# Weights of a head pair in eleven transfers, and another order of all four computing engines

**Profile.** One profiled execution on the slowest core, in us unless ns is written; L12 is line 12 of the kernel. 1 busy time (PEld: TensorE's weight loads), 2 busy tenths in 40 slices (PEclk: granted clock), 3 DMA queues, 4 the chain that ended last, 5 costly groups with the idle time before them and its releaser, 6 DMA issues.

```text
span 691.4 us, 20794 instructions; the slowest of 8 cores (670.0 to 691.4 us)
## 1 busy us (share of the span) xinstructions
PE 614.9 (89%) x8578; PEld 518.8 (75%) x8578; DVE 539.4 (78%) x1229; ACT 447.4 (65%) x971; POOL 372.4 (54%) x678
## 2 busy tenths in 40 slices
PE   8988684769999999999988998999978988999998
PEld 7777563557887788778867886788767867888897
DVE  3657998878789989999998999499976776792452
ACT  3238866778568867985897588657965355436262
POOL 2020346885488478867875887368746883400000
PEclk9998786788789999999999999699997997999999
DMA  8603040022001300220022004000020003000000
GB/s 235 230 1 84 1 155 2 1 84 72 1 2 51 121 2 2 101 72 1 3 101 71 3 1 158 14 1 3 16 71 2 2 7 134 2 1 3 2 0 16
DMA packets 9342, 31.63 MB, mean 46 GB/s; under 512 B 800, under 2 KB 3616, under 8 KB 9120
## 3 DMA queue, kind: packets, MB, share of 16 engines
q1 hardware_dynamic: 9248, 30.32, 13.4%
HBM read 30.05 MB, written 0.26 MB: 44 GB/s over the span
## 4 chain that ended last, share of the span: by engine, by line
PE 48%; POOL 22%; DVE 13%; issue 7%; ACT 7%; DVEq 0%; POOLq 0%; ACTq 0%
PE bank L737 37%; POOL LZ L2770 10%; POOL LT L2767 10%; PE bank L211 4%; PE bank L615 3%; DVE acc L2002 3%; PE bank L829 3%; ACT Ztf L1407 2%; DVE LA L2151 2%; PE bank L838 2%; DVE X L1999 1%; ACT acc L1407 1%; DVE Pd L2117 1%; POOL kdec L2710 1%; DVE Rs L2002 1%
## 5 line engine op out<-in xcount | busy, mean ns | idle before, releaser
L2002 DVE SCALAR_TENSOR_TENSOR acc<-bank,vc,acc 128x255 f32<-128x255 f32 (+2 forms) x432 | 176.0, 471 | 14.7 <-ACT acc L1407 14.7
L2770 POOL TENSOR_TENSOR LZ<-LZ,LT 128x120 f32<-128x120 f32 (+26 forms) x217 | 105.4, 486 | 17.0
L1999 DVE TENSOR_TENSOR X<-KQ,Fl 128x640 f32<-128x640 f32 x128 | 110.4, 887 | 1.0 <-ACT Fl L1408 0.9
L2767 POOL TENSOR_TENSOR LT<-LA,LZ 128x120 f32<-128x120 f32 (+26 forms) x217 | 102.1, 470 | 15.9
L737 PE MATMUL bank<-xT,WK 128*128 128x256 f32 x320 | 86.0, 419 | 11.1 <-DVE acc L2002 9.3
L1407 ACT ACTIVATE Us<-bank 128x128 f32<-128x128 f32 x128 | 34.5, 277 | 86.0 <-PE bank L737 84.7
L737 PE MATMUL bank<-X 128*32 128x20 f32 (+3 forms) x4096 | 78.8, 210 | 7.7 <-issue 6.5
L737 PEld LDWEIGHTS bank<-X 128*32 128x32 f32 x4096 | 66.6, 115 | 24.3 <-issue 19.0
L737 PEld LDWEIGHTS bank<-xT,WK 128*128 128x128 f32 x320 | 64.4, 210 | 26.4 <-DVE acc L2002 14.8
L2710 POOL TENSOR_TENSOR kdec<-KQ,Fe 128x256 f32<-128x256 f32 x64 | 50.5, 808 | 61.3 <-PE bank L838 57.2
L1407 ACT ACTIVATE acc<-bank,vc 128x256 f32<-128x256 f32 x144 | 60.3, 472 | 19.7 <-PE bank L737 18.6
(11 more groups left out here) (197 smaller groups left out, 1319.2 us busy)
## 6 DMA issues: line engine op xcount, KB each, us to landing
WK<-in_wkq SPq DMA_DIRECT2D x8, 1408.0 KB, 8.5
WV<-in_wv SPq DMA_DIRECT2D x8, 1152.0 KB, 6.5
wu<-in_wu SPq DMA_DIRECT2D x8, 512.0 KB, 7.4
WO<-in_wo SPq DMA_DIRECT2D x8, 256.0 KB, 5.1
wdh<-in_wd SPq DMA_DIRECT2D x1, 1024.0 KB, 10.6
cs<-in_cst SPq DMA_DIRECT2D x1, 472.0 KB, 12.7
wl<-in_wlow SPq DMA_DIRECT2D x1, 320.0 KB, 12.3
vc<-in_vec SPq DMA_DIRECT2D x1, 312.5 KB, 17.7
```

The source lines that it names most:

```text
L1999: return e.tensor_tensor(o, a, b, op)
L2002: return e.scalar_tensor_tensor(out=o, in0=a, scalar=sc, in1=b, op0=op0, op1=op1)
L2767: e.tensor_tensor(tmp, LA[:, j + 1:32, 8 * (j % R) + j // R].unsqueeze(2).broadcast_to([P, rr, cc]), LZ[:, j, 0:cc].unsqueeze(1).broadcast ...
L2770: e.tensor_tensor(LZ[:, j + 1:32, 0:cc], LZ[:, j + 1:32, 0:cc], tmp, SUB).then_inc(g_row, 1)
```

**Timings so far.**

| what | value |
|---|---|
| time, median of three | 694.85 us (691.65, 695.14, 694.85) |
| span of the profiled execution, slowest core | 691.4 us, beside the 691.65 us of the fastest timed run |
| spans of the eight cores | 670.0 to 691.4 us |
| TensorE matmul busy | 614.9 us, 89% of the span |
| VectorE, ScalarE, GpSimd busy | 539.4, 447.4, 372.4 us |
| chain that ended last | TensorE 48%, GpSimd 22%, VectorE 13%, issue 7%, ScalarE 7% |
| DMA | 30.32 MB on the main queue, 13.4% of the 16 engines |

**Reference program.**

```python
x = x + 0.5 * ffn(layernorm(x))
x = x + attn(layernorm(x))
x = x + 0.5 * ffn(layernorm(x))
# attn: 16 heads, DK = DV = 128, R = 4 keys and values a token, chunks of 64 tokens
q = silu(short_conv(x @ Wq.T)); k = silu(short_conv(x @ Wk.T)); v = silu(short_conv(x @ Wv.T))
q, k = l2norm(q), l2norm(k);    beta = sigmoid(x @ Wb.T)
log_alpha = -exp(A_log) * softplus(x @ Wf1.T @ Wf2.T + dt_bias)
# per head, chunk by chunk with a carried state S (gated delta rule):
#   M = tril(k . decay . beta k),  u = solve(I + M, v - (k exp(G)) S)
#   o = SCALE * ((q exp(G)) S + attn u),  S = exp(glast) S + kdec^T u
o = rmsnorm(o) * onorm_w * sigmoid(x @ Wg1.T @ Wg2.T + ...)
return o @ Wo.T
```

**Modification.** The two weight buffers of a pair become eleven with a semaphore each, so that a block is loaded again as soon as its own readers are through. The host lays the weights out by block. The four engines' orders are replaced throughout, with the bank and buffer of each use now written out. The last pairs keep one `warm(2)` of 52, and the `warm(4)` of each step of the loop goes. All other operations, their shapes and their engines stay.

```diff
-        WK = sb("WK", [P, 2, 11 * P])
-        WV = sb("WV", [P, 2, 9 * P])
+        WK = sb("WK", [P, R + 1, 2, 2, P])
+        WF = sb("WF", [P, 2, P])
+        WV = sb("WV", [P, R, 2, 2, P])
+        WG = sb("WG", [P, 2, P])
...
-            def load_wk(s):
-                if s < NS:
-                    w.wait_ge(p_decay, every(s - 1, 1))
-                    w.wait_ge(p_k, every(s - 1, 5))
-                    e.dma_start(WK[:, :, :], pair_of(wkq, s)).then_inc(d_wk, 16)
+            def load_k(s, b):
+                w.wait_ge(p_k, nth(s - 1, 5, b))
+                e.dma_start(WK[:, b], wk[s, b]).then_inc(d_wk[b], 16)
...
             def project_k(s, b):
-                w.wait_ge(d_wk, 16 * (s + 1))
+                w.wait_ge(d_wk[b], 16 * (s + 1))
...
             project_k(0, 4)
+            project_v(0, 0)
             decay(0)
-            project_v(0, 0)
             project_v(0, 1)
-            beta()
             total(0)
             project_k(1, 0)
+            products(0, 0, 0)
             project_k(1, 1)
-            project_k(1, 2)
-            products(0, 0, 0)
             products(0, 0, 1)
+            beta()
...
                 rhs(p - 3, 1, 7)
                 solve(p - 3, 0, 7)
-                warm(4)
                 solve(p - 3, 1, 7)
...
+            turn(last - 1, 2)
+            third(last - 2, 1)
+            update(last - 2, 0, 0)
+            fourth(last - 2, 1)
+            rhs(last - 2, 0, 1)
+            project_v(last, 0)
+            solve(last - 2, 1, 0)
...
             solve(last - 1, 0, 1)
-            warm(2)
-            warm(2)
-            warm(2)
-            warm(2)
-            warm(2)
-            warm(2)
-            update(last - 1, 1, 0)
-            warm(2)
+            rhs(last - 1, 1, 1)
             update(last - 1, 0, 1)
```

More of the change, by code:

```diff
@@ L466, in build @@
             ffn2 = ffn_tiles(False, late)
-        d_vc, d_wk, d_wv = (sem(f"d_{n}") for n in ("vc", "wk", "wv"))
+        d_vc, d_wf, d_wg = (sem(f"d_{n}") for n in ("vc", "wf", "wg"))
+        d_wk = [sem(f"d_wk{i}") for i in range(R + 1)]
+        d_wv = [sem(f"d_wv{i}") for i in range(R)]
         d_wo = [sem(f"d_wo{i}") for i in range(2)]
@@ L500, in mean_of, with turns @@
             return b[:, :] if j is None else b[:, 0:2 * P].rearrange("p (h t) -> p h t", h=2)
[L502 to L509, removed]
+        def turns(uses, emptied):
+            before, latest = {}, {}
+            for what, j, s, i in uses:
+                before[what, j, s] = i, latest.get(i)
+                latest[i] = emptied(what, j, s)
             return before
@@ L541, in bank_uses @@
+                ("turn", 3, 7, 0), ("ms", 0, 6, 1), ("out", 0, 6, 1), ("ms", 0, 7, 0), ("out", 0, 7, 1), ("ms", 1, 7, 0),
+                ("out", 1, 7, 1),
             ]
         def acc_uses():
-            last = NS - 1
             return [
[L547 to L554, removed]
-            ]
@@ new lines, in load_u @@
+            def load_u(i):
+                w.wait_ge(p_k, every(NS - 1, 5))
+                w.wait_ge(p_v, every(NS - 1, 4))
+                w.wait_ge(p_decay, every(NS - 1, 1))
+                w.wait_ge(p_gate, every(NS - 1, 1))
+                e.dma_start(ffn2.wu[:, 2 * i:2 * i + 2], wu[:, 2 * i:2 * i + 2]).then_inc(ffn2.d_wu[i], 16)
+            for b in range(R + 1):
+                load_k(0, b)
+            load_f(0)
+            e.dma_start(vc[:, :], vec).then_inc(d_vc, 16)
+            for b in range(R):
+                load_v(0, b)
@@ L596, in stream @@
+            load_g(0)
+            load_wo(0)
+            load_wo(1)
+            for p in range(NS):
+                if p + 1 < NS:
+                    for b in range(R + 1):
+                        load_k(p + 1, b)
+                    load_f(p + 1)
+                if p >= 1:
                     if p >= 3:
                         load_wo(p - 1)
[L598 to L602, removed]
+                    for b in range(R):
+                        load_v(p, b)
+                    load_g(p)
@@ L605, in build @@
+            load_wo(NS - 1)
+            for i in range(4):
+                load_u(i)
         TURN_BANK, DOWN_BANK, GATE_BANKS = (4, 3), (5, 6), (2, 4, 7)
@@ L1022, in delta_tensor @@
             products(0, 3, 3)
+            turn(0, 1)
             products(0, 3, 4)
[L1024 to L1027, removed]
+            total(1)
+            project_v(0, 3)
             for p in range(2, NS):
+                third(p - 3, 1)
+                update(p - 3, 0, 0)
+                fourth(p - 3, 1)
+                rhs(p - 3, 0, 1)
+                project_k(p, 0)
+                solve(p - 3, 1, 0)
+                project_k(p, 1)
+                update(p - 3, 1, 0)
+                solve(p - 3, 0, 1)
+                rhs(p - 3, 1, 1)
+                update(p - 3, 0, 1)
+                solve(p - 3, 1, 1)
+                rhs(p - 3, 0, 2)
+                update(p - 3, 1, 1)
+                solve(p - 3, 0, 2)
+                turn(p - 2, 2)
+                rhs(p - 3, 1, 2)
+                update(p - 3, 0, 2)
+                solve(p - 3, 1, 2)
                 rhs(p - 3, 0, 3)
+                products(p - 1, 0, 0)
+                update(p - 3, 1, 2)
                 solve(p - 3, 0, 3)
-                update(p - 3, 1, 2)
-                update(p - 3, 0, 3)
-                turn(p - 2, 3)
                 rhs(p - 3, 1, 3)
@@ L1242, in delta_tensor @@
             update(last - 1, 1, 2)
-            warm(2)
-            warm(2)
-            warm(2)
-            warm(2)
             rhs(last - 1, 1, 3)
+            turn_v(last, 1)
             update(last - 1, 0, 3)
+            solve(last - 1, 1, 3)
             rhs(last - 1, 0, 4)
-            solve(last - 1, 1, 3)
-            warm(2)
+            update(last - 1, 1, 3)
             solve(last - 1, 0, 4)
-            update(last - 1, 1, 3)
             update(last - 1, 0, 4)
@@ L1303, in delta_tensor @@
             output(last - 1)
+            solve(last, 1, 0)
             rhs(last, 0, 1)
[L1305 to L1318 removed]
+            update(last, 1, 0)
@@ L1319, in delta_tensor @@
+            solve(last, 0, 1)
+            rhs(last, 1, 1)
+            update(last, 0, 1)
+            solve(last, 1, 1)
+            rhs(last, 0, 2)
+            update(last, 1, 1)
+            solve(last, 0, 2)
+            rhs(last, 1, 2)
+            update(last, 0, 2)
+            solve(last, 1, 2)
+            warm(2)
             rhs(last, 0, 3)
-            warm(2)
-            solve(last, 1, 2)
+            update(last, 1, 2)
             solve(last, 0, 3)
-            warm(2)
-            update(last, 1, 2)
+            rhs(last, 1, 3)
@@ L1325, in delta_tensor @@
             update(last, 0, 3)
-            rhs(last, 1, 3)
+            solve(last, 1, 3)
             rhs(last, 0, 4)
-            warm(2)
-            solve(last, 1, 3)
+            update(last, 1, 3)
             solve(last, 0, 4)
-            warm(2)
-            update(last, 1, 3)
+            rhs(last, 1, 4)
             update(last, 0, 4)
-            rhs(last, 1, 4)
-            rhs(last, 0, 5)
             solve(last, 1, 4)
             mean_square(last, 0)
+            rhs(last, 0, 5)
@@ L1338, in delta_tensor @@
             update(last, 1, 4)
-            warm(2)
+            solve(last, 0, 5)
             rhs(last, 1, 5)
-            solve(last, 0, 5)
-            warm(2)
-            warm(2)
+            update(last, 0, 5)
             solve(last, 1, 5)
-            update(last, 0, 5)
+            rhs(last, 0, 6)
             update(last, 1, 5)
-            rhs(last, 0, 6)
+            solve(last, 0, 6)
             rhs(last, 1, 6)
             output(last, 0)
-            warm(2)
-            solve(last, 0, 6)
@@ L1352, in delta_tensor @@
             solve(last, 1, 6)
             update(last, 0, 6)
+            rhs(last, 0, 7)
             update(last, 1, 6)
-            rhs(last, 0, 7)
+            solve(last, 0, 7)
+            rhs(last, 1, 7)
             net.turn(0)
-            rhs(last, 1, 7)
-            warm(2)
-            solve(last, 0, 7)
-            warm(2)
             solve(last, 1, 7)
@@ L1919, in delta_scalar @@
             solve(last - 1, 0, 5)
-            shift(last)
             place(last, 0)
             place(last, 1)
+            shift(last)
             solve(last - 1, 1, 5)
@@ L1927, in delta_scalar @@
             solve(last - 1, 0, 6)
-            turned_v(last, 3)
+            turned_v(last, 2)
             second(last, 0)
@@ L1943, in delta_scalar @@
             third(last, 1)
+            turned(last, 3)
+            solve(last, 0, 0)
             fourth(last, 1)
@@ L1946, in delta_scalar @@
             solve(last, 1, 0)
+            update(last, 1, 0)
             solve(last, 0, 1)
-            update(last, 1, 0)
             solve(last, 1, 1)
@@ L1953, in delta_scalar @@
             solve(last, 1, 3)
+            out_square(last, 0)
             solve(last, 0, 4)
-            out_square(last, 0)
```

(229 more changed lines are left out.)

944 lines of the change are left out of this document (410 added, 534 removed), and 21 rows, old and new, of tables (b, last).

**After the run.** Change in run time: +3.6%.

| | before | after |
|---|---|---|
| time, median | 693.25 us (684.29 to 695.14) | 721.21 us (709.39 to 728.81) |
| ratio after to before | | 1.0355, 95% interval 1.0278 to 1.0432 |
| spans of the cores in the profiled execution | 670.0 to 691.4 us | 688.9 to 715.5 us |
| TensorE, VectorE, ScalarE, GpSimd busy | 614.9, 539.4, 447.4, 372.4 us | 636.0, 560.3, 469.1, 410.4 us |

The ratio is taken over comparable runs; the medians over all runs, two of which were disturbed on one die after the change. The kernel is slower by 3.6%, about 25 us. TensorE has 116 matmul records fewer (8462 instead of 8578, for 58 matmuls of two records each), and is busy for 21 us more.

A forecast was written before the change was run, and what follows sets the result against it. TensorE was taken to bound the kernel for most of its length. The sum was 694.85 - 3 (steady stretches) - 6 (start) - 2 (warm matmuls) + 2 (lower clock), about 686 us, range 670 to 702 us.

The forecast's parts named there:

- The transfers in eleven parts are worth nothing by themselves: Weight loading: no wait for a weight transfer stands among the listed waits, so worth nothing alone, but they allow the order.
- 3 us in the steady stretches: From 200 to 520 us, four stretches of 80 us: reordered matmuls win back part of 4 us each, 3 us counted.
- 6 us were to come back at the start: From 40 to 120 us: starting VectorE's levels earlier removes about half of TensorE's 13.9 us accumulator wait, 6 us counted.
- The 51 warm matmuls: At the end: removing them saves 14 us of TensorE's work, mostly where it would wait anyway, so 2 us gained.
- a partly lower clock: At the end, without the warm matmuls: the TensorE clock partly falls, charged as 2 us lost.
- The strongest other way: Last 90 us: clock falls to 0.78, real matmuls take up to 20 us more, perhaps 14 shown; about 700 us; no separate chance.

**Why the prediction was wrong.**

The kernel after took 721.21 us against 693.25 us, 3.6% longer. The main cause of the measured outcome is the new order itself, in two places. With the weights in eleven transfers and every engine in the old order the kernel took 682.75 us, ratio 0.9883. With the new order behind the loop alone added (and all but one of the unread matmuls left out there, as in the change) it stood at 1.0078, and with the new order throughout at 1.0355. So the order behind the loop costs about 13.5 us, that of the loop and ahead of it about 19 us, and the transfers give 8 us back; each ratio is known to within 0.5 to 0.8%, that is 4 to 5 us. The traces agree. From the start of the first chain to the start of the seventh, the kernel before took 405.0 us, with the transfers alone 398.2 us, with the new order behind the loop added 408.3 us, and the kernel after 425.2 us. From there to the end all four took 101.5 to 102.8 us.

The prediction was 686 us, range 670 to 702 us, with 0.60 on faster. Point by point:

- "The transfers in eleven parts are worth nothing by themselves." Wrong, and to the good side: alone they brought 1.2% (0.7 to 1.7%). A step from one pair's chain to the next took 64.9 us instead of 67.2 us. The price was argued from the list of waits, in which no weight transfer stood, and that reading was right: before the change every weight transfer had landed at least 2.4 us ahead of its first use. Part of the gain goes with the clock, 6.8 us at half speed in four steps before and none with the transfers alone. Why it stays up is open.
- The new order was to win 3 us in the steady stretches. Wrong sign. I took the 4 us of idle time in 80 us as an upper bound for a gain and gave no thought to a loss. From the start of the first chain to the last product (a matmul with X as both operands) the kernel after took 412.7 us, the old order with the same transfers 396.5 us. Steps between chains took 68.4 us instead of 64.9 us. What they are made of is shown below.
- 6 us were to come back at the start. That did not happen. The waits of TensorE on the accumulator did shrink from 13.9 to 6.1 us, even more than the half that was counted on, and the first chain still began at 174.7 us instead of 171.9 us: other waits, on VectorE's Pd and ScalarE's kdT, stood in their place. The 3 us between the two are no clear loss either. Over all kernels that begin in the new order on all four engines the first chain started at 171.4 to 180.3 us, over those that begin in the old one at 170.1 to 175.8 us. Taking the largest wait for the gain was the failed step.
- The 51 warm matmuls were said to stand where TensorE would wait anyway: 2 us gained, 2 us lost for a partly lower clock. This step failed in the old order, where it can be tested alone: with only the warm matmuls out, the last product to the end took 116.3 us instead of 103.3 us and the kernel 2.2% longer (1.0 to 3.3%). The clock was at 1.2 GHz, half speed, for 60 us instead of 10 us. The row that carried the mistake was the busy share beside the clock: it was read as an effect of real work, of which the warm matmuls were a part that could be spared. The term was also mis-sized: the row counts records, and its 106 are 53 matmuls of two records each, 29 us of TensorE's time and not 14 us; the diff took 52 of the 53.
- The strongest other way was put at about 700 us, by a clock of 0.78 in the last 90 us. The clock fell to 0.50 for about 50 us, and the end grew by 12 to 13 us, close to the 14 us named. That closeness is luck. In the kernel after, 11 of these 12 us stand ahead of the seventh chain, where the kernel before had no warm matmul either. From the start of that chain on it took 102.8 us without warm matmuls, 101.6 us in the old order with them, and 108.8 us with all 53 put back into the new order. So it is not the loss of the warm matmuls at their old places that made the kernel after slower; putting them back left it at 1.0326, the same as 1.0355 within the intervals.

What grew ahead of the seventh chain is seen in two stretches. The first is the loop. In four steps from the second chain to the sixth the kernel after took 277.3 us with 23.9 us at half clock, the old order with the same transfers 259.8 us with none (medians). On one core of each, the old order first:

```profile
236.00:495.00 259.00, 243.31 (x4031) 207.23 (x4028) 245.59 (x545) 207.72 (x455) 200.11 (x365) 1.00 0.15 41
245.00:521.00 276.00, 256.52 (x4043) 218.35 (x4045) 255.97 (x546) 219.03 (x467) 217.75 (x365) 0.96 0.13 39
```

Among the cores of the kernel after, the one with the fewest us at half clock (17) took 274 us and the one with the most (38) 284 us, so a microsecond at half clock goes with about half a microsecond of time. By an estimate from these two, about 12 of the 17.5 us go with the lower clock. VectorE has more to do as well: in the step from the fifth chain to the sixth it was busy for 64.0 to 64.9 us on the eight cores, instead of 61.3 to 61.6 us, with its X products at 976 instead of 892 ns. On the three cores whose clock stayed up in that step it took 66.3 to 66.7 us, not 64.8 to 65.7 us. For one step, that from the second chain to the third, a part of the loss is isolated: GpSimd took up a preparation for the fourth pair, waited 6.5 us on VectorE for it and held up the row elimination of the third. With that one call moved the step fell from 72.1 to 68.3 us and its time at half clock from 10.2 to 3.4 us. For the other steps nothing is isolated, and whether the low clock there follows from waits or makes them is open. GpSimd in the old order and the rest in the new brought the X products to 906 ns, but a step to 74 us, by new waits, so it does not tell how much of the loss the longer products make.

The second stretch goes from the end of the sixth chain to the start of the seventh. It took 32.0 us before and 41.2 us after. TensorE executes 647 matmul records in it instead of 589 and is at half clock for 20.5 us instead of 10.2 us. Which of the two comes first was not tested. The clock is still low when the seventh chain starts, and warm matmuls placed from there on come too late for this stretch. That putting them back in other places would repair the new order was not tried.

The Trainium skill, "TensorE: Matmul & The Clock Gate", Part 1, "What's actually happening", says that the throttled state is the default and activity releases it. The traces agree: on core 3 the granted clock of 600 to 630 us was 1.00 with the warm matmuls and 0.54 in the old order without them, and 0.50 in the new one.

The Trainium skill, "ScalarE: Activation LUTs", "What ACT_TABLE_LOAD costs", gives about 1283 ns for a load and some 2.66 us for a switch with its drain. The 1283 ns stand in the traces. With 12 of the 74 loads taken out, the first chain to the last product took 413.1 us instead of 412.7 us, so no such price lay on the path here.

**What to carry to other kernels.**

Read a busy share together with the clock of the same stretch, and ask which of the instructions that keep it up would go: matmuls that nobody reads may be the cheapest part of a serial chain. Split a change of order by joining the old and new orders at a common point, and cost its data movement alone; here the half that had been thought worthless was the one worth keeping. An order is a matter of all engines at once: with one engine's old order put into the new kernel it was 10% slower than before, not 3.6%. Before a stage is blamed, see whether the event that bounds it has itself moved: cut at the last product, the end seemed to lose 12 us, and cut at the start of the seventh chain it lost 1 us.

**What the runs showed of the hardware that was not expected.**

- VectorE's products of two SBUF operands took 892 ns in the mean in the old order and 976 ns in the new, the same instruction on the same data, and GpSimd's kexp products 730 and 967 ns (over the cores, 882 to 894 and 971 to 995 ns, 729 to 740 and 898 to 967 ns). In the kernel with the eleven transfers alone and in the kernel after these are the rows:

```profile
L2012 DVE TENSOR_TENSOR X<-KQ,Fl 128x640 f32<-128x640 f32 x128 | 110.9, 892 | 1.6 <-ACT Fl L1421 1.6
...
L2723 POOL TENSOR_TENSOR kexp<-KQ,Fe 128x256 f32<-128x256 f32 x64 | 45.0, 730 | 7.2 <-ACT Fe L1421 7.2
```

```profile
L2002 DVE TENSOR_TENSOR X<-KQ,Fl 128x640 f32<-128x640 f32 x128 | 123.1, 976 | 2.3 <-PE bank L768 2.1
...
L2715 POOL TENSOR_TENSOR kexp<-KQ,Fe 128x256 f32<-128x256 f32 x64 | 60.3, 967 | 0.0
```

  The Trainium skill, "GPSIMD Engine Reference", section 1, "Specifications", says that GpSimd's SBUF interfaces are shared with VectorE, with contention where VectorE has two SBUF inputs. The traces agree. An X product with no GpSimd instruction beside it took 792 to 833 ns in the kernel after and 798 to 845 ns with the transfers alone; one with GpSimd busy for over 80% of its length took 1010 and 894 ns in the mean. The new order leaves 136 of the 1024 products undisturbed, the old one 386. GpSimd's kexp products took 730 ns in the mean without an X product beside them with the transfers alone, and 1207 ns with one in the kernel after.
- With smaller transfers on the same queue (17,568 packets for 30.32 MB instead of 9,248) and all else as before, the kernel was faster and not slower, 0.9883 (0.9833 to 0.9934), though no weight had come late.
